# A decoder layer on eight cores: the second batch's x is transferred earlier, and eight more zero products stand ahead of the row layout

## What was changed

The transfer of the second batch's transposed x, which stood behind all four context slices of batch 0, stands behind the first of them. In the list of operations, four letters "z" (eight zero products of 128x256) are put between the projections of batch 0 and their row layout. The rest of ORDER is the same letters, broken into other lines.

```
-WARM = 14
+WARM = 18
...
-aaavmibikmmkrrmmrrmmmkktvdtmtssmmssuuxxxxtssmuuymxmymqxssmxxduumymuuyt000t00t00ssmxs00xvmks0yxuummmqvmmxmsxmmu
+azzzzaavmibikmmkrrmmrrmmmkktvdtmtssmmssuuxxxxtssmuuymxmymqxssmxxduumymuuyt000t00t00ssmxs00xvmks0yxuummmqvmmxms
...
-            def load_ctx(b):
-                for n in range(NSL):
+            def load_ctx(b, slices):
+                for n in slices:
                     k0, kn = slice_keys(n)
                     sp.dma_start(ctx_t[b][:, k0:k0 + kn], a["ctx"][b, :, k0:k0 + kn]).then_inc(ctx_in_sem[b][n], 16)
...
             sp.dma_start(wc[:, WC_FIRST:], a["wc"][:, WC_FIRST:]).then_inc(w_rest, 16)
-            load_ctx(0)
+            load_ctx(0, range(1))
             sp.dma_start(xT[1][:], a["xt"][1]).then_inc(xt_in_sem[1], 16)
+            load_ctx(0, range(1, NSL))
             sp.dma_start(ident[:], a["ident"]).then_inc(ident_in, 16)
...
-            load_ctx(1)
+            load_ctx(1, range(NSL))
```

More of the change, by code:

```diff
@@ L201, in streams @@
         o=[(name, "e", b, 0) for b in range(B) for name in ("sum_t", "stat3", "rstd3", "apply3", "out")])
-WARM = 14
+WARM = 18
 ORDER = """
-aaavmibikmmkrrmmrrmmmkktvdtmtssmmssuuxxxxtssmuuymxmymqxssmxxduumymuuyt000t00t00ssmxs00xvmks0yxuummmqvmmxmsxmmu
[L208 to L215, removed]
+azzzzaavmibikmmkrrmmrrmmmkktvdtmtssmmssuuxxxxtssmuuymxmymqxssmxxduumymuuyt000t00t00ssmxs00xvmks0yxuummmqvmmxms
+xmmuduytxxmmummssmmmksmummmuyxtmmmsssmmxyumssxxsmzz0mssmmmmuumxmdu11dmtexxmssssmmumkssmmuummxkdumssssmmyzzmxxu
+mssssmmummssxxmummx1mmssssm1xxummtummxxssmmussyxmmxxsxsuxmmssummussmssmummuup1mmssvssmssmme11uxuummxxssmmu1mss
+mmssxmxutmssmuxxmssmmuummssssdyx1vvxxmmsseummuvmsssmmsuxx1msuxxmssxsmmxumummssssmmum1xssmumssmtumsmsuummmsxxsx
+uuymsssexxxxxmmxsumssxmumsxmsumssmumssssmmdxuumxmssmussmmummssssxmmuutssmmuummwxxswsmuysxxsmmsxxsexuxmmssumssm
+mexeeusmssswwmmumssmuumssmmxxuuxmmssssmmummss22xtuwwwm2ssmssmmuumssmmsusmmssummumssxwwxssxmmuummssmssmyuxxuxxx
+xxxmssmmuumxxmssssmmummmssu2twssm2uussxm2xmmwwsszummxssssuyuuss2mmmssxusxxxsmmxu2mmswssms2uumxxxss22tuussxxmss
+m2muxxxmwssussmmussuysmmmmsssuussus2suxx2xxsstussusswwcxxxussssyuxuss22uxssussc2222uuuxxx2y33h333h3hz3hhj33zz3
+33hhh3jhjh333hh33jj3hh3hjhhhj3hhjhhhhjjhjhhhjhhjhjjhooojooozzzzzzoooo
 """
```

## The program it belongs to

```
def _attn(q_in, k_in, v_in, wq, bq, wk, bk, wv, bv, wo, bo, causal):
    Q = (q_in @ wq + bq).reshape(Bq, Sq, H, HD)        # H = 16, HD = 8
    Kp = (k_in @ wk + bk).reshape(Bq, Sk, H, HD)
    V = (v_in @ wv + bv).reshape(Bq, Sk, H, HD)
    scores = einsum('bqhd,bkhd->bhqk', Q, Kp) / sqrt(HD)
    if causal:
        scores = where(mask, scores, -inf)
    a = softmax(scores)
    return einsum('bhqk,bkhd->bqhd', a, V).reshape(Bq, Sq, Dm) @ wo + bo
def _moe(x, ...):
    topw, topi = top_k(softmax(xf @ rw + rb), 2)
    combine = zeros((T, E)).at[arange(T)[:, None], topi].add(softmax(topw))
    h = gelu(einsum('td,edf->etf', xf, w1) + b1)
    eo = einsum('etf,efd->etd', h, w2) + b2
    return einsum('etd,te->td', eo, combine)
x = _layernorm(x + _attn(x, x, x, ..., causal=True))              # x: (16, 256, 128) float32
x = _layernorm(x + _attn(x, encoder_output, encoder_output, ...)) # context: (16, 1601, 128)
x = _layernorm(x + _moe(x, ...))
```

## Baseline

| What | us |
|---|---|
| time, median of 3 runs | 269.06 (268.93 to 271.63) |
| the profiled execution's own time | 272.5 |
| its span on the slowest core (core 5) | 270.9 |
| spans of the 8 cores | 266.7 to 270.9 |
| TensorE busy on core 5 | 252.9 (93%) |
| VectorE busy | 221.4 (82%) |
| ScalarE busy | 201.3 (74%) |
| GpSimd busy | 116.9 (43%) |

### Its profile

The page is one execution under the profiler, slowest core; times in us unless marked ns, Lnnn a source line. Parts: engine busy times, 40 slices in busy tenths (PEclk is TensorE's granted clock), DMA queues, the critical chain, the costliest instruction groups (busy, mean ns, idle before and its releaser), DMA issues.

```text
span 270.9 us, 7067 instructions; the slowest of 8 cores (266.7 to 270.9 us)
## 1 busy us (share of the span) xinstructions
PE 252.9 (93%) x2747; PEld 146.5 (54%) x2747; DVE 221.4 (82%) x466; ACT 201.3 (74%) x312; POOL 116.9 (43%) x199
## 2 busy tenths in 40 slices
PE   6579998999999999999999999999999899999994
PEld 2455655543443434454334363344432799999993
DVE  2839856679899999988899988989877396897885
ACT  3427764576668697988999878889999677996840
POOL 8008614363306531301001878659885067321342
PEclk9979999999999999999999999999999999999999
DMA  6932341015411587500000222303110310004001
GB/s 131 319 119 58 94 93 36 2 40 111 111 41 44 113 165 160 124 0 2 4 0 2 78 80 80 97 22 100 59 40 4 117 43 0 2 0 157 2 0 42
DMA packets 12769, 18.24 MB, mean 67 GB/s; under 512 B 2992, under 2 KB 6976, under 8 KB 12736
## 3 DMA queue, kind: packets, MB, share of 16 engines
q1 hardware_dynamic: 12592, 17.63, 24.7%
q10 hardware_dynamic: 144, 0.16, 0.3%
HBM read 15.05 MB, written 2.74 MB: 66 GB/s over the span
## 4 chain that ended last, share of the span: by engine, by line
PE 70%; DVE 16%; ACT 5%; DMA 4%; issue 2%; SPq 1%; POOL 0%; POOLq 0%; DVEq 0%
PE ps L285 70%; DVE m_raw_c L285 12%; DMA xT<-in_xt 4%; ACT pt L285 3%; DVE mx L285 1%; SPq L595 1%; DVE h_lo L285 1%; DVE fin L285 0%; DVE o_tok_s L285 0%; ACT qx L285 0%; ACT x1t L285 0%; DVE bst_e L285 0%; DVE rsum_s L285 0%; DVE rest_k L285 0%; POOLq L295 0%
## 5 line engine op out<-in xcount | busy, mean ns | idle before, releaser
L285 DVE TENSOR_REDUCE m_raw_c<-ps 128x1 f32<-128x512 f32 (+1 forms) x208 | 124.3, 663 | 10.4 <-PE ps L285 9.7
L285 ACT ACTIVATE pt<-ps 128x1024 f32<-128x1024 f32 (+2 forms) x122 | 115.2, 982 | 17.2 <-PE ps L285 15.8
L285 PE MATMUL ps<-pt,vc 128*9 128x256 f32 (+1 forms) x832 | 61.1, 381 | 0.3 <-ACT pt L285 0.2
L285 PE MATMUL ps<-kx,qx 64*128 64x512 bf16 (+1 forms) x256 | 59.2, 335 | 2.1 <-DVE m_raw_c L285 0.8
L285 PE MATMUL ps<-qx,kx 64*128 64x256 bf16 (+1 forms) x416 | 47.7, 272 | 0.5 <-ACT pt L285 0.3
L285 PEld LDWEIGHTS ps<-kx,qx 64*128 64x128 bf16 x256 | 18.5, 93 | 35.7 <-DVE m_raw_c L285 14.7
L285 POOL TENSOR_TENSOR m_top<-mx,one 128x8 bf16<-128x8 f32 (+1 forms) x18 | 3.6, 201 | 68.3 <-DVE mx L285 68.2
L285 PEld LDWEIGHTS ps<-qx,kx 64*128 64x128 bf16 (+1 forms) x416 | 20.4, 95 | 18.0 <-ACT pt L285 8.8
L285 ACT ACTIVATE ht<-ps,wc 128x256 f32<-128x256 f32 x64 | 25.8, 472 | 2.7 <-PE ps L285 2.1
L285 PEld LDWEIGHTS ps<-pt,vc 128*9 128x9 f32 (+1 forms) x832 | 15.0, 89 | 22.9 <-issue 13.7
L285 DVE TENSOR_TENSOR h_lo<-ht,h_hi 128x512 fp32r<-128x512 f32 x32 | 23.6, 756 | 3.0 <-ACT h_hi L285 2.6
(11 more groups left out here) (163 smaller groups left out, 410.2 us busy)
## 6 DMA issues: line engine op xcount, KB each, us to landing
stage<-in_w SPq DMA_DIRECT2D x16, 256.0 KB, 2.8
kx<-ck_scr SPq DMA_DIRECT2D x16, 150.1 KB
ck_scr<-k_part SPq DMA_DIRECT2D x18, 128.0 KB, 2.4
comb_rows<-comb_scr SPq DMA_DIRECT2D x8, 256.0 KB, 3.8
kx<-ck_scr SPq DMA_DIRECT2D x16, 100.1 KB
ctx_t<-in_ctx SPq DMA_DIRECT2D x6, 256.0 KB, 9.1
kx<-ck_scr SPq DMA_DIRECT2D x16, 50.0 KB
rows<-in_rows SPq DMA_DIRECT2D x1, 512.0 KB, 8.7
```

What stands on the lines that cost most here:

```text
L285: instruction = op(*args, **kwargs)
```

## Measured

Change in run time: -0.57%.

| | before | after |
|---|---|---|
| median of 20 executions, us | 270.01 | 268.66 |
| lowest to highest, us | 268.93 to 274.17 | 268.25 to 268.94 |
| spans of the 8 cores in the profiled execution, us | 266.7 to 270.9 | 265.7 to 267.0 |

The ratio is 0.9943, with a 95% interval of 0.9925 to 0.9961: 1.35 us less by the medians. The three executions known ahead of the change had a median of 269.06 us; twenty have 270.01. Over the 20 executions after, the time is 1.5 to 1.7 us above the slowest core's span, as it was in the profiled one of before (272.5 against 270.9).

What follows compares the result with a forecast made beforehand. TensorE was taken to bound the kernel, 252.9 us busy of 270.9. Bringing the slowest span from about 267.5 us to 266.7 to 267.1 gains 0.3 to 0.7 us on 269.06, giving 268.6 us, between 267.8 and 269.6.

Steps and rivals of the forecast that it cites:

- its sum: Slowest core's span: from about 267.5 us to 266.7 to 267.1 on all cores, a gain of 0.3 to 0.7 us.
- The zero products cost nothing: Gap before the first batch's row layout: eight zero products, about 1.2 us at full rate, fit in 1.82 us, delaying nothing.
- the 0.6 us by which the prediction saw such a core held back: Ahead of the row layout: a core whose clock is still at half when the zeros run is held back about 0.6 us.
- What the zero products buy: Behind the first gap: may keep the clock; core 0, granted 0.57 there, ended at 267.3 us, core 3 without drop 266.7.
- How long the wait for x is in an ordinary execution: Before batch two's first product: 0.19 us on core 3, 2.95 on core 5; an execution seldom holds one like core 5.
- The absolute time, 268.6 us: Whole kernel: all cores at 266.7 to 267.1 us; the profiled execution adds 1.6 us to its span.
- The landing: Second batch's transposed x: without three context slices (0.53 MB) ahead, at some 300 GB/s, lands about 1.8 us sooner.
- The slices moved back: Remaining context slices come about 0.4 us later; core 3 reads the second only at about 15.4 us, so nothing new waits.
- The way to the other side: Zeros run at half clock hold a core back, or a shifted start leaves drops in most executions: 270.5 us.

## Review

### Why the prediction was right, and where its sum was too small

**The cause.** The time fell because TensorE no longer waits for the transposed x of the second batch. With the move of that transfer alone the kernel took 268.74 us, against 269.94 for the kernel before on the same chip (ratio 0.9937); with the zero products alone it took 270.22 (ratio 1.0009, interval 0.9983 to 1.0036). Both together take 268.66 us.

**How a wait at 12 us becomes time at the end.** The start of TensorE's first product of the second batch, against the core's span, in the profiled executions:

| kernel, core | waited for x | product starts at | span | span less start |
|---|---|---|---|---|
| after, core 0 | 0 | 11.60 | 265.7 | 254.1 |
| move alone, core 5 | 0 | 12.82 | 267.1 | 254.3 |
| before, core 3 | 0.19 | 12.25 | 266.7 | 254.4 |
| zeros alone, core 4 | 1.57 | 14.06 | 268.3 | 254.2 |
| x behind two more transfers, core 5 | 2.35 | 14.90 | 269.3 | 254.4 |
| zeros alone, core 7, clock 0.994 | 1.73 | 13.63 | 269.3 | 255.7 |
| before, core 5, clock 0.994 | 2.95 | 14.98 | 270.9 | 255.9 |
| x behind two more transfers, core 2, clock 0.988 | 4.72 | 16.69 | 273.2 | 256.5 |

In the 56 core traces of the seven profiled kernels, the last column is 254.1 to 254.5 us on the 50 whose clock held after the wait, and 255.6 to 256.5 on the six where it fell. So nothing later takes up a wait, within these 0.4 us: it reaches the end, and a clock drop behind it adds 1.4 to 2.3 us over the 254.2 us of an ordinary core. The same column also shows that the change works only ahead of that product: nothing behind it became faster or slower.

**The zero products cost nothing: right.** The prediction put them at 1.2 us in a gap of 1.82. On six cores they took 1.04 us and on two 1.08 and 1.25; the row layout followed 0.78 to 0.97 us after them, always about 1.8 us after the projections ended, as without zeros. So on no core did it come later for them. That includes the core where they took longest, on which the projections ahead of them had taken 1.91 us instead of 1.03; the 0.6 us by which the prediction saw such a core held back did not come.

**What the zero products buy: nothing that could be measured.** The prediction saw a half clock behind that gap on one core, which ended 0.6 us above one without it (267.3 against 266.7), and took it for what an ordinary execution holds ("an ordinary execution holds a core like core 0, seldom one like core 5"). That step failed. Of the 40 profiled cores without zeros in that gap only this one had the half clock behind it, and none of the 16 with them; that is too few to show that zeros prevent it. Alone, the zeros moved the median by nothing that can be measured (270.22 against 269.94 us). A mean clock of 0.994 came up on 2 of 96 cores in the 12 executions of the move without zeros, once with the longest span of all (267.7 us, an execution of 269.36), and on none of 160 cores with both changes. That would fit a rare drop which the zeros prevent, but the two cases were seen as spans and clocks only, so whether they stood behind that gap is open.

**How long the wait for x is in an ordinary execution: too small.** From three executions (median 269.06) the prediction held a slowest span of 267.5 us to be usual, took the wait from a core with 0.19 us and one with 2.95 and called the second rare, and got 0.3 to 0.7 us of gain. This term of its sum was too small; the profile that it read already had a third core with a wait of 0.93 us. The slowest of eight cores is rarely a core with the usual wait. In a second profile of the kernel before, seven cores waited, for up to 1.26 us, and none had a drop. Of 28 executions of before, the 20 without a drop on the slowest core had a median of 269.82 us: about 1.1 us above the two kernels with the early transfer (268.66 and 268.74), with no drop in it. The 8 with a drop had 271.4 us. The gain by the medians of 20 is 1.35 us, about twice the top of the forecast gain.

**The absolute time, 268.6 us against 268.66 measured,** was right because the prediction put all cores at 266.7 to 267.1 us, where cores that do not wait end (265.7 to 267.0 in the profile after), and added the 1.6 us between span and time. The size of the gain was wrong by the side of before: 269.06 us stood for a kernel whose median over twenty executions is 270.01. That the time was hit this closely owes something to luck, as the next paragraph shows.

**The landing: about as reckoned, but not shown to be for that reason.** The prediction took 0.53 MB less ahead of the transfer at 300 GB/s, so a landing 1.8 us sooner, which "removes core 3's wait and more than half of core 5's". By that, as an estimate from the table, core 5 would have kept about 1.1 us of its wait (landing at 13.1 us) and ended near 267.3 us, above the 267.1 us that the sum then used for all cores. In fact no core waited. Between the two profiled executions the landing came 1.1 to 2.6 us sooner on seven cores (12.2 to 10.7 us on core 3) and 4.6 us sooner on core 5 (14.9 to 10.3). Of this, 1.4 to 2.0 us is that SyncE issues the transfer sooner, at 3.4 to 3.7 us instead of 4.8 to 5.4, because it no longer issues three slices first; on core 3 that is 1.4 of the 1.5 us. The time from issue to landing changed less: it was 6.9 to 9.5 us behind four context slices and 6.0 to 7.8 behind one, and on two cores it grew; only on core 5 was its part (2.6 of 4.6 us) the larger. Over all profiled cores its median is 7.65 us behind four slices (24 cores) and 7.15 behind one (16 cores). The Trainium skill, page "DMA: Bandwidth & Descriptors", section "Queues, rings and completion order", says that each engine takes the descriptors of a ring in order. The traces fit that, but a transfer moved in the program also moves in its time of issue, and no run here sets the bytes ahead apart from the issue.

**The slices moved back: right.** TensorE waits for none of the context slices two to four; the only wait for a context transfer, 0.3 to 0.7 us on five cores of the kernel after, is for the first slice, whose place in the queue is the same; two cores of the kernel before had it too, for 0.4 and 0.5 us.

**The way to the other side** (a shifted start leaves a drop in most executions, 270.5 us) did not come: the lowest mean clock in 20 executions of 8 cores is 0.997.

### What to carry to other kernels

Where one engine is nearly always busy, as TensorE is here (93% of the span), an early wait of it can be paid in full at the end; look for the transfer it waits for, and what stands before it in the queue but is needed later. On eight cores, judge such a wait by the slowest core over many executions, not by the median core of one profile: here four cores of the first profile did not wait, one waited 0.19 us, the worst 2.95, and the executions' median stood 1.35 us above what removing the wait gave. Zero products in a gap are worth something only where a drop occurs that ends up on the slowest core; ahead of the row layout they were free and did nothing measurable. Put into a longer wait, for an x transferred later still, they brought the time from 274.69 to 272.19 us and the cores with a mean clock of 0.994 or less from 16 of 32 to 1 of 80.

### What the runs showed of the hardware

The same transfer, at the same place in the queue and behind the same bytes, landed 6.9 to 9.5 us after its issue on the eight cores of one execution of the kernel before. The core with the latest landing, at 14.9 us where the others had 12.2 to 12.7, was the slowest core, at 270.9 us against 267.3 or less.

The clock fell behind idle times of under 2 us, and not by idle time alone. On a core with zero products ahead of the layout, the granted clock fell behind a wait of 1.73 us, while in the run with the x transferred later still a core had a granted clock of 1.00 behind 2.35 us. On core 0 of the kernel before, the row layout behind a gap of 1.82 us ran near half rate (2.74 us for what takes 1.49 on other cores with the same gap, at a granted clock of 0.57 between 8 and 12 us), as the timeline of TensorE there shows:

```profile
8.25 2.74 PE L285 MATMUL ps<-qk_part,sel 32*128 32x256 bf16 x48 [1.82 <-DVE qk_part L285]
```

The Trainium skill, page "TensorE: Matmul & The Clock Gate", section "HAM oscillation — how this bites in real kernels", describes a wait for a transfer after which the next products start at the lower clock. The traces agree for the longest waits only: behind 2.95, 3.41, 3.54 and 4.72 us the four products of the second batch took 2.07 to 2.08 us, against 1.03 us on cores that had not waited. Behind 3.06 and 1.73 us they took 1.29 and 1.22 us, and the granted clock fell to half only after they had begun; behind 2.35 us they took 1.13 us and it did not fall.

The time of the very first products varies too. The four products of the first batch's projections, in one execution of the kernel after, took 1.03 us on core 3 and 1.91 us on core 1. Both began them at 5.3 us. The second batch's first product began at 11.84 and 12.81 us, and the cores ended at 266.0 and 267.0 us; so with the wait gone, this is most of what still parts these two cores. A lower clock would explain it, but the records show a granted clock of 1.00 on both from the start, so the cause is not shown.
